# Closing of a cross attention and routing of a mixture of experts built as one stage instead of two

## What was changed

The two stages become one, `build_close_route`. The routing's constants, its load of the router weights (third behind two other loads that the stage begins with) and the prefetch of the experts' weights move to the start of the closing. TensorE computes the logits of group n one step after it has turned that group's `x`. The functions of the routing (`maximum`, `shift`, ..., `mark_second`, `count`, `dispatch`) are those of before; their order on the engines is new: the first half runs its whole softmax and choice, and 12 of its 16 batches are marked ahead of the second half's choice. Logits lie in banks 7 and 0.

```diff
-    LOGITS, COUNTS, XE = 0, 2, 4
+    LOGITS, COUNTS, XE = (7, 0), 2, 4
+    HALF = NG // 2
+    RUN = 4
 # SyncE
                 sp.dma_start(w_o[:, :], w_out).then_inc(loaded, 16)
                 sp.dma_start(b_v[:, :], col(b_value)).then_inc(loaded, 16)
+                sp.dma_start(w_r[:, :], inp['L0_ffn_w_router'][:, :]).then_inc(loaded, 16)
+                prefetch(sp, later, arrived)
 # TensorE
+                def logits(n):
+                    pe.wait_ge(xT_done, n + 1)
+                    if n == HALF:
+                        pe.wait_ge(oT_copied, NG)
+                    for j in range(GB):
+                        at = (n % HALF * GB + j) * E16
+                        mm = nc.tensor.matmul(core.psum[:, LOGITS[n // HALF], at:at + E16], core.xT[:, n * GB + j, :], w_r[:, :], start=True, stop=True)
+                    mm.then_inc(logit_ready, 1)
-                pe.wait_ge(loaded, 32)
+                pe.wait_ge(loaded, 48)
                 for t in range(STEPS):
                     if t + 2 < NG:
                         turn_branch(t + 2)
                     if t < NG:
                         project(t)
                     if 0 <= t - 3 < NG:
                         turn_x(t - 3)
+                    if 0 <= t - 4 < NG:
+                        logits(t - 4)
+                pe.wait_ge(consts, 3)
+                count(0)
+                for b in range(CH - RUN):
+                    dispatch(b)
+                count(1)
+                for b in range(CH - RUN, B):
+                    dispatch(b)
 # ScalarE
-                act.wait_ge(loaded, 32)
+                act.wait_ge(loaded, 48)
...
+                    if t - 2 == NG - 1:
+                        exponential(0)
                     if 0 <= t - 2 < NG:
                         normalise(t - 2)
                     if 0 <= t - 3 < NG:
                         copy_xT(t - 3)
+                exponential(1)
 # VectorE
                     if t + 2 < NG:
                         blend(t + 2)
+                    if t == NG:
+                        maximum(0)
+                        shift(0)
                     if 0 <= t - 1 < NG:
                         offsets(t - 1)
                     if t < NG:
                         statistics(t)
+                for step in (add_up, invert, normalise, best, best_index, index_numbers, choose, first):
+                    step(0)
+                maximum(1)
+                shift(1)
+                for step in (rank, position, slots, overflow, slots_in):
+                    step(0)
+                    {rank: add_up, position: invert, slots: normalise}.get(step, lambda c: None)(1)
+                mark_first(0)
+                for b in range(1, CH - RUN + 1):
+                    mark_first(b)
+                    mark_second(b - 1)
+                for step in (best, best_index, index_numbers, choose, first):
+                    step(1)
+                for b in range(CH - RUN + 1, CH):
+                    mark_first(b)
+                    mark_second(b - 1)
+                for step in (rank, position, slots, overflow, slots_in):
+                    step(1)
+                for b in range(CH, B + 1):
+                    if b < B:
+                        mark_first(b)
+                    mark_second(b - 1)
-                for step in (maximum, shift, add_up, invert, normalise, best, best_index, index_numbers, choose, first, rank, position, slots,
-                             overflow, slots_in):
-                    for c in range(2):
-                        step(c)
-                for b in range(B + 1):
-                    if b < B:
-                        mark_first(b)
-                    if b >= 1:
-                        mark_second(b - 1)
```

More of the change, by code:

```diff
@@ L434, in _, with build_close_route @@
                         aggregate(t - 3)
-def build_close1(core, w_out, b_value, vmean, recip_all):
-    nc = core.nc
+def build_close_route(core, w_out, b_value, vmean, recip_all, taken, slot_read, prob, iota256, later=()):
+    nc, inp = core.nc, core.inp
     O_BANK, Y_BANK, X_BANK, GUARD_BANK = 0, 2, 5, 7
     NY = 3
+    LOGITS, COUNTS, XE = (7, 0), 2, 4
+    CH = B // 2
+    HALF = NG // 2
+    RUN = 4
     with Stage(core, "close1") as st:
@@ L456, in build_close1, with part @@
         x_done, x_turned, xT_done, guard_step, guard_sum = (st.sem(n) for n in ("x_done", "x_turned", "xT_done", "guard_step", "guard_sum"))
+        w_r = st.sb("w_r", [C, E16])
+        iota16 = st.sb("iota16", [T, E16])
+        upto = st.sb("upto", [T, T], BF16)
+        onesb = st.sb("onesb", [T, T], BF16)
+        mx = st.sb("mx", [T, B])
+        lg = st.sb("lg", [T, B, E16])
+        rs = st.sb("rs", [T, B])
+        rr = st.sb("rr", [T, B])
+        pr = st.sb("pr", [T, B, E16])
+        top = st.sb("top", [T, B, 8])
+        idx = st.sb("idx", [T, B, 8], U32)
+        idf = st.sb("idf", [T, B, 2])
+        chosen = st.sb("chosen", [T, B, 2, E16], BF16)
+        ranks = st.sb("ranks", [T, B, 2, E16])
+        pos = st.sb("pos", [T, B, 2])
+        first_slot = st.sb("first_slot", [T, B, 2])
+        over = st.sb("over", [T, B, 2])
+        slot_in = st.sb("slot_in", [T, B, 2])
+        d1 = st.sb("d1", [T, 4, SLOTS])
+        disp = st.sb("disp", [T, 4, SLOTS])
+        arrived, consts, logit_ready, counted, xe_ready, xe_done = (st.sem(n) for n in (
+            "arrived", "consts", "logit_ready", "counted", "xe_ready", "xe_done"))
+        max_done, shifted, exp_done, sum_done, recip_done, prob_done, top_done, idx_done, idf_done, chosen_done = (st.sem(n) for n in (
+            "max_done", "shifted", "exp_done", "sum_done", "recip_done", "prob_done", "top_done", "idx_done", "idf_done", "chosen_done"))
+        ranked, pos_done, first_done, slot_done, over_done, slot_in_done, d1_done, disp_ready = (st.sem(n) for n in (
+            "ranked", "pos_done", "first_done", "slot_done", "over_done", "slot_in_done", "d1_done", "disp_ready"))
         STEPS = NG + 5
+        def part(c):
+            return slice(c * CH, (c + 1) * CH)
         def group(n):
@@ L474, in _ @@
                 nc.gpsimd.memset(eps[:, :], EPS).then_inc(eps_ready, 1)
+                nc.gpsimd.iota(iota16[:, :], pattern=[[1, E16]], base=0, channel_multiplier=0, allow_small_or_imprecise_dtypes=True).then_inc(consts, 1)
+                nc.gpsimd.tensor_copy(onesb[:, :], core.ones[:, :]).then_inc(consts, 1)
+                nc.gpsimd.affine_select(out=upto[:, :], in_=core.ones[:, 0:T], compare_op=ALU.is_ge, fill=0.0, base=0,
+                                        pattern=[[1, T]], channel_multiplier=-1).then_inc(consts, 1)
+                nc.gpsimd.iota(iota256[:, :], pattern=[[1, SLOTS]], base=0, channel_multiplier=0, allow_small_or_imprecise_dtypes=True).then_inc(consts, 1)
                 for n in range(NG):
@@ L506, in turn_x, with count, dispatch @@
                     mm.then_inc(x_turned, 1)
+                def logits(n):
[6 more added lines that the diff above has]
+                    mm.then_inc(logit_ready, 1)
+                def count(c):
+                    pe.wait_ge(chosen_done, c + 1)
+                    counts = core.psum[:, COUNTS + c, :].rearrange("p (g k e) -> p g k e", g=CH, k=2)
+                    nc.tensor.matmul(counts, upto[:, :], chosen[:, part(c), :, :], start=True, stop=False)
+                    nc.tensor.matmul(counts[:, :, 1, :], onesb[:, :], chosen[:, part(c), 0, :], start=False, stop=True).then_inc(counted, 1)
+                def dispatch(b):
+                    pe.wait_ge(disp_ready, b + 1)
+                    if b >= 8:
+                        pe.wait_ge(xe_done, b // 2 - 3)
+                    nc.tensor.matmul(core.psum[:, XE + (b // 2) % 4, (b % 2) * SLOTS:(b % 2 + 1) * SLOTS], core.x[:, b, :], disp[:, b % 4, :],
+                                     start=True, stop=True).then_inc(xe_ready, 1)
                 turn_branch(0)
@@ L539, in copy_xT, with exponential @@
                     nc.scalar.activation(core.xT[:, group(n), :], bank(X_BANK, n, 2), ACT.Identity).then_inc(xT_done, 1)
+                def exponential(c):
+                    act.wait_ge(shifted, c + 1)
+                    nc.scalar.activation(pr[:, part(c), :], lg[:, part(c), :], ACT.Exp).then_inc(exp_done, 1)
                 copy_oT(0)
@@ L549, in _ @@
                         copy_xT(t - 3)
+                exponential(1)
+                for q in range(B // 2):
+                    act.wait_ge(xe_ready, 2 * q + 2)
+                    nc.scalar.activation(taken[:, :, 2 * q:2 * q + 2, :], core.psum[:, XE + q % 4, :].rearrange("p (b e s) -> p e b s", b=2, e=E16),
+                                         ACT.Identity).then_inc(xe_done, 1)
             @block.vector
@@ L573, in offsets, with wide, flat, pairs @@
                                                    op0=ALU.mult, op1=ALU.mult).then_inc(offset_done, 1)
+                def wide(t, w):
```

(161 more changed lines are left out.)

## What the kernel has to compute

```python
# second branch, its end (o: 16 heads side by side)
x = _layernorm(x + (o @ Wo + bo))
# third branch: 16 experts, two per token, 16 slots per expert and batch
g = jnp.einsum('btc,ce->bte', x, w_router)
gate_probs = jax.nn.softmax(g, axis=-1)
top_k_probs, ei = jax.lax.top_k(pb, K)                 # K = 2
flat = ei.swapaxes(0, 1).ravel()
one_hot = jax.nn.one_hot(flat, E, dtype=jnp.int32)
pos = jnp.cumsum(one_hot, axis=0) * one_hot            # place of a token in its expert's queue
pos = jnp.max(pos.reshape(K, T, E).swapaxes(0, 1), axis=-1) - 1
buf = buf.at[ei2.ravel(), pos.ravel()].set(xr, mode='drop')   # then the experts work on buf
```

## Where the time went without the edit

| | |
|---|---|
| median of 3 runs | 1303.58 us (1302.85 to 1307.63) |
| profiled execution: its time, its span | 1307.2 us, 1305.4 us |
| TensorE, VectorE, ScalarE, GpSimd busy | 86%, 74%, 66%, 42% of the span |
| mean granted TensorE clock | 0.939 |

### One profiled run, no edit

The page is one execution under the profiler, slowest core; times in us unless marked ns, Lnnn a source line. Parts: engine busy times, 40 slices in busy tenths (PEclk is TensorE's granted clock), DMA queues, the critical chain, the costliest instruction groups (busy, mean ns, idle before and its releaser), DMA issues. The chain is left out here.

```text
span 1305.4 us, 27643 instructions
## 1 busy us (share of the span) xinstructions
PE 1122.6 (86%) x10294; PEld 883.3 (68%) x10295; DVE 971.7 (74%) x2377; ACT 867.9 (66%) x1652; POOL 544.8 (42%) x601
## 2 busy tenths in 40 slices
PE   7649999984786699999969999999999847888886
PEld 3327777774335477777768888888988735666664
DVE  5947777653857589999936777777777838999996
ACT  5627888851345578888835666666676627888885
POOL 3956767620027323333320111011111166999994
PEclk9958999985889799999979999999999959999999
DMA  4000000002000200000010000000000000000000
GB/s 109 1 7 2 2 3 2 2 3 49 1 1 1 57 2 2 2 2 2 2 32 1 1 2 1 2 1 2 2 1 2 1 3 1 10 11 9 18 10 17
DMA packets 23255, 12.20 MB, mean 9 GB/s; under 512 B 8906, under 2 KB 22806, under 8 KB 23126
## 3 DMA queue, kind: packets, MB, share of 16 engines
q1 hardware_dynamic: 22550, 10.44, 3.3%
q10 hardware_dynamic: 576, 0.00, 0.0%
HBM read 8.34 MB, written 2.10 MB: 8 GB/s over the span
## 5 line engine op out<-in xcount | busy, mean ns | idle before, releaser
L1613 POOL TENSOR_TENSOR xattn_rstd<-xattn_ve,pow_half 128x1 f32<-128x1 f32 x32 | 17.6, 550 | 333.6 <-DVE xattn_ve L1852 333.6
L1815 DVE TENSOR_REDUCE xattn_negmax<-psum 128x4 f32<-128x308 f32 x128 | 61.2, 478 | 92.9 <-PE psum L1688 92.9
L1756 ACT ACTIVATE xattn_uv<-psum 128x616 f32<-128x616 f32 x124 | 84.8, 684 | 41.4 <-PE psum L1665 41.4
L1761 ACT ACTIVATE xattn_sc<-xattn_sc 128x308 f32<-128x308 f32 x128 | 58.9, 460 | 64.3 <-DVE xattn_sc L1822 60.7
L698 POOL TENSOR_TENSOR xattn_sc<-xattn_sc,xattn_negmax 128x616 f32<-128x616 f32 x64 | 77.7, 1214 | 52.1 <-DVE xattn_negmax L982 52.1
L1665 PE MATMUL psum<-ctxT,xattn_at 96*128 96x154 f32 x512 | 89.5, 297 | 1.5 <-DVE xattn_bt L1868 1.4
L1688 PE MATMUL psum<-xattn_uv,xT 128*128 128x308 f32 x256 | 87.6, 423 | 0.9 <-DVE xattn_uv L1871 0.9
L921 ACT ACTIVATE attn_pT<-psum 128x1024 f32<-128x1024 f32 x64 | 65.3, 1020 | 34.3 <-PE psum L799 34.3
L987 DVE TENSOR_REDUCE attn_negmax<-psum 128x8 f32<-128x1024 f32 x64 | 77.7, 1215 | 13.8 <-PE psum L781 13.8
L1665 PE MATMUL psum<-ctxT,xattn_bt 96*128 96x154 f32 x512 | 87.9, 294 | 0.0
L987 DVE TENSOR_REDUCE ffn_negmax<-psum 128x8 f32<-128x1024 f32 x64 | 78.0, 1219 | 8.0 <-PE psum L781 8.0
(11 more groups left out here) (322 smaller groups left out, 3349.5 us busy)
## 6 DMA issues: line engine op xcount, KB each, us to landing
x<-in_x_dram SPq DMA_DIRECT2D x8, 256.0 KB, 4.7
out_dram<-x SPq DMA_DIRECT2D x8, 256.0 KB, 2.6
front_cin<-in_ctx_dram SPq DMA_DIRECT2D x4, 231.0 KB
w_gate<-in_L_ffn_w_gate_dram SPq DMA_DIRECT2D x1, 512.0 KB, 4.4
w_up<-in_L_ffn_w_fc_dram SPq DMA_DIRECT2D x1, 512.0 KB, 6.6
w_down<-in_L_ffn_w_proj_dram SPq DMA_DIRECT2D x2, 256.0 KB, 5.9
xattn_wq<-in_L_xattn_Wq_dram SPq DMA_DIRECT2D x1, 512.0 KB, 4.5
xattn_wo<-in_L_xattn_Wo_dram SPq DMA_DIRECT2D x1, 512.0 KB, 7.4
```

The costliest lines, as they stand in the source:

```text
L1613: nc.gpsimd.tensor_tensor(rstd[:, b % 2:b % 2 + 1], ve[:, b % 2:b % 2 + 1], core.pow_half[:, 0:1], ALU.pow).then_inc(rstd_done, 1)
L1756: nc.scalar.activation(uv[:, n % 2, :, :, 2 * nk * j:2 * nk * (j + 1)], core.psum[:, bank:bank + 2, 0:WIDE].rearrange("p u (b k) -> p u b ...
L1761: nc.scalar.activation(probabilities(u), probabilities(u), ACT.Exp, scale=scale).then_inc(p_ready, 1)
L1815: nc.vector.tensor_reduce(negmax[:, u % 2, :], scores(u), X_AXIS, ALU.max, negate=True).then_inc(max_step, 1)
```

## Expected

VectorE was taken as the bound: free at about 300.1 us, then 35.6 us of routing plus 2, 1 and 0.6 us, so marks end at about 339, 15.5 us earlier; forecast 1288 us, range 1281 to 1295.

## Measured

Faster: a run takes 1.5% less time than it did.

The changed kernel takes 1285.43 us (1285.14 to 1286.63, four runs), the kernel before 1305.61 us (1302.85 to 1308.04) beside it. The ratio is 0.985, with a 95% interval of 0.982 to 0.987. It is faster, by 20.2 us in the medians.

The account below looks back on a forecast made before the run.

Parts of the forecast that it names:

- 15.5 us were forecast to the end of the marks: End of VectorE's routing: the last mark was to end at about 339 us instead of 354.4, 15.5 us earlier.
- Three groups delay the last projection by up to 2.6 us: TensorE in the closing: logits of three groups, 0.86 us each, stand ahead of the last projection, delaying it up to 2.6 us.
- nearly full: TensorE in the steady closing: taken as busy for 24.31 of 31 us, with idle ends.
- 0.6 us to the third load at the stage's start: Start of the merged stage: the third load there was to cost 0.6 us.
- Separate halves no longer hide each other's latency, 2 us; another 1 us for the first count: VectorE's routing: some 20 steps lose 0.1 us each, 2 us; the first count adds 1 us.
- The 35.6: VectorE's routing: 36.4 us less 0.8 us for first-half maximum and shift, which fit into the wait for the last rstd.
- The 3 us: VectorE's routing: 2 us for separate halves plus 1 us for the first count.
- The rival, the whole closing at clock 0.50,: Closing: stalls hold clock 0.50, TensorE's 24.31 us become 43, routing ends 3 us later, 1307 us; chance of slower 0.03.

## Afterwards

### Why the prediction was right, and where its sum was off

The forecast was 1288 us, within 1281 to 1295, and faster. The time is 1285.43 us. The mechanism was right and the gain was sized too small: 15.5 us were forecast to the end of the marks, and they end 18.6 us earlier, counted from the start of the stage (the issue of the closing's first load).

- **The main cause.** VectorE bounds the routing with some 36 us of work. Before, it stood idle for 20.5 us between its last closing row (297.49) and this work (317.97), but for one maximum, while TensorE and a load were on the path: the drain of the closing, the router weights up to 304.10, then 13.83 us of logits at clock 0.50. Now it starts at once. With the logits alone moved back behind the closing the kernel took 1296.2 us and the stage 10.9 us more. So 10.9 of the 18.6 us come from computing the logits inside the closing. The other 7.7 us are parted by the times in that run's trace and not by runs of their own: 3.7 us for the boundary and the weights' load that no longer stand in the way, and 4.1 us for working on the halves one by one. With only the old order of the halves put back the kernel took 1289.7 us and the stage 5.0 us more, 0.6 of them from a slower start of the closing.
- **"Three groups delay the last projection by up to 2.6 us": this is the term that failed.** The step was that eight logits passes for each of three groups, put on TensorE ahead of the closing's last projection, hold that projection up. I read "nearly full" from 24.31 us busy in 31 and took TensorE for the pace of the closing. From the first inverse root to the last are 20.86 us now and were 20.82 before: the logits cost 0.04 us. A loop across two other engines sets the pace: GpSimd's inverse root takes 1.40 us, then VectorE computes that group's offset and the next group's statistics and variance, 1.69 us in which it shows no wait for TensorE, and GpSimd starts again. That makes the period of 3.09 us in both traces. With a second root in each group the kernel took 1293.1 us and the period grew by 1.0 us. The room was limited, though: with the logits of four groups computed twice the closing grew by 1.5 us, in one execution.
- **"0.6 us to the third load at the stage's start".** The first inverse root comes 9.05 us after the stage's first DMA issue, 8.80 before: 0.25 us. Other traces of the merged stage have 9.03 to 9.69 us there, so this size is loose.
- **"Separate halves no longer hide each other's latency, 2 us; another 1 us for the first count".** Predicted were 35.6 + 2 + 1 = 38.6 us from the first free moment of VectorE to the last mark; they took 334.02 - 296.03 = 37.99 us. That this is so near is partly luck, since two errors stand against each other. The 35.6 were too low: they are the 36.4 us from 317.97 on, less a maximum and a shift of the first half, but that maximum ran at 311.14 and was not among the 36.4, so 36.0 should have been left. With the old order put back VectorE needed 36.2 us for these steps. The 3 us were too high: against those 36.2 us the separate halves cost 1.8 us, of which the wait for the count is 0.2 us.
- **The rival, the whole closing at clock 0.50,** did not come: from the second to the last root the granted clock was 1.00, as before the change, with TensorE busy for 17.34 of 17.75 us against 14.08 of 17.71. It fell after TensorE had idled in the drain of the closing: 0.63 over the last logits, and 0.53 from 298.3 to 306.8 us, where TensorE was busy for 3.18 of 8.50 us. The Trainium skill, "TensorE: Matmul & The Clock Gate", section "What's actually happening", has the clock follow how busy the engine has been. The closing and its drain agree, but the logits that stood alone do not: TensorE worked through them without a gap, for 13.83 us before and for 13.70 us with the logits moved back, and the clock stayed at 0.50. The measurement decides; why it stayed is open.

The terms add up: the sum gives 339.3 us unrounded, which is 15.1 us earlier; plus 2.6, 0.35 and 0.6 for the three terms that were too high in all, that is some 18.6 us.

### What to carry to other kernels

Before putting work on an engine that looks full, look for what repeats: if in every period two other engines wait only for each other, and none of their rows waits for the busy engine, that engine still has room, up to its lead. Lengthening the loop by one instruction, as the second root did, tests it. When the bound engine of a short stage idles at the seam with the stage ahead, ask which operand it waits for and whether that can be made group by group in the stage ahead; the order within the new stage is worth less than the earlier start (4 to 5 us against 10.9 here). Here the work that stood alone at the seam also ran at the lower clock: eight logits passes took 0.96 us inside the closing, and 64 of them 13.83 us alone, 1.73 us per eight.

### What the runs showed of the hardware that I had not expected

GpSimd's inverse root of 128x4 took 1.39 to 1.42 us in the first five groups of the closing and 1.01 us in the last three, in both kernels. The long ones are those beside which VectorE runs its `copy_predicated` of 128x512 (in the changed kernel at 283.10 for 0.73 us, the root from 283.27); from the sixth group on there is none. With two roots per group the one beside that copy took 1.40 us and the one right behind it 1.00, in the same group. The Trainium skill, "SBUF — State Buffer", section "Who interferes with whom", says that a VectorE instruction with two SBUF inputs (here mask and data) contends with a GpSimd instruction that reads SBUF. The trace agrees, with 0.4 us per root. The same section of the Trainium skill calls the shared ports an exclusive lock; a root that waited for the whole rest of the copy would lose 0.56 us here (283.83 - 283.27), and the measured 0.4 decides. Since the root is in the pacing loop, five such copies cost the closing about 2 us, an estimate; moving them was not tried.

The prefetch of the experts' weights now runs beside the start of the closing instead of beside the logits, and disturbs little that the traces show: from VectorE's first masked copy of `oT` to the second root are 277.08 - 268.37 = 8.71 us, and were 278.58 - 269.94 = 8.64 us before.

```profile
268.40:277.08 8.68, 8.67 (x64) 8.53 (x64) 5.72 (x24) 3.85 (x8) 1.42 (x1) 0.82 0.91 162
```

In this window of the changed kernel the DMA share is 0.91 at 162 GB/s; in the kernel before it was 0.01 at 3 GB/s in the 8.68 us up to its second root.
